# Written-out drain periods, logits by rows, 28 slot scatters a period and an earlier table load in a block-plus-experts kernel

## Chip, cores, metric

One Trainium2 chip, one core. The metric is the device time of one execution in microseconds (us). The kernel before has a median of 716.4 us in three runs (713.82, 716.87, 716.40).

## What is computed

Input x is 4 sequences of 1024 tokens of 256 floats. The output is x + mix(xn) + moe(xn), xn being the layer-normed x:

```python
h = layer_norm(xn); hh = time_shift(h)              # mix, first half
k, v, r = mixes of h and hh @ Wk.T, Wv.T, Wr.T
x1 = xn + sigmoid(r) * wkv(k, v) @ Wo.T
h = layer_norm(x1); hh = time_shift(h)              # mix, second half
kv = silu(mix @ Wkey.T) @ Wval.T                    # Wkey 1024x256
mix = x1 + sigmoid(mix @ Wcr.T) * kv
logits = xn @ gate_w.T                              # 8 experts, best 2 per token
moe = sum over the 2 experts of gain * ((silu(xn @ w1.T) * (xn @ w3.T)) @ w2.T)
```

## The kernel before

The 4096 tokens are 8 blocks of 512 (`NB`). Every engine has its program written by hand as a list of steps, and an engine runs its own list strictly in that order; steps of different engines meet only at semaphores. Matrix products are made from a high and a low part of each operand, three products in place of one.

**Stage 1** (blocks 0 and 1 of the mix among the first norms of all 8 blocks): `norm_spread`, `norm_out` (DVE), `norm_turn` (PE transposes), `norm_turned` (ACT). For the logits PE's `norm_gate(g)` (L1531) holds the gate weights (128x8) and moves the 512 tokens through, so they come out as 8x512; ACT's `gate_out` copies them, PE's `norm_back` (L1538) turns them back in four small transposes, ACT's `logits(g)` copies again.

**Stage 2**, periods p = 2 to 9. In period p the engines work on block n = p+1 (first half), a = p (second norm), c = p-1 (the 8 `keys(c, q)` L1553 and 8 `values(c, q)` L1647), f = p-2 (`gated_turn`, `finished`), and on expert e = p-1 (scaling and splitting its weights into fp16 halves; SP stores them in a scratch in HBM). A steady period is the same for p = 2 to 6; periods 7 and 8 are the drain, in which there is no new block n. The loop is one text with `if there(...)` for what a period lacks.

**Routing** runs beside stage 2: DVE finds the two experts and gains, `route_slots` (period 4) gives each token's two slots, and POOL scatters 64 times 128 pairs to `slot_scratch` (`put_slots`, L514), `PUT` = 24 in period 4, 24 in 5 and 16 in 6. POOL's list for a period is `mix_root(p)` (L498 to L506), the rstd that ACT's `second_norm(p)` (L647) waits for, and then that period's scatters. ACT's `table_in` (L616) waits until all 64 have landed and loads the table; the wait stands in ACT's own list, near the end of period 6. DVE's `route_rows` uses the table in period 7; then POOL gathers the first rows.

**Stage 3**: 71 tiles of 128 slots. SP loads the experts' halves back to SBUF (`load_expert`, L379, two DMAs of 768 KB each), as soon as in period 8 the buffers under them are free: it waits for w_st, m_wo, m_low[CMK] and m_acc, the last counted by DVE's `summed(a)` (L1240). PE: `up(i)` (L1786) and `down(i)` (L1797); the hidden rows are turned by a DMA transpose (`turn_hidden`, L431) between them. POOL gathers the rows and adds the results to the output (L559).

## Time and profile before

| what | us |
|---|---|
| median of three runs | 716.4 |
| the profiled execution's own time | 713.89 |
| its span, first to last instruction | 712.1 |
| PE / DVE / ACT / POOL busy in it | 650.8 / 470.8 / 430.7 / 326.6 |
| granted TensorE clock, mean | 0.98 |

Outside the span lie 1.8 us. PE is busy for 91% of the span. The chain that ended last is 55% PE, 15% POOL (12% the scatters of L514), 10% DVE and 7% DMA. A group of instructions is named by its line, its engine, its operation and the tiles it writes and reads; a bracket behind a row says how long the engine sat idle before it and which instruction released it.

### The profile page before, as it was taken

What the parts mean: (1) busy time and instruction counts of PE and PEld (TensorE: products, weight loads), DVE (VectorE), ACT (ScalarE), POOL (GpSimd) and SP (SyncE); (2) the same over time, 40 slices, a digit from 0 to 9 for tenths busy, and PEclk for the clock granted to TensorE, in tenths of its full rate; (3) what the DMA queues carried; (4) which work ended last, traced back from release to release, by engine and by line L of the source; (5) the groups of instructions that cost most, each with busy time, mean ns of one, the idle gap of its engine ahead of it and who ended that gap; (6) DMA issues with size and microseconds to landing.
All of it is one profiled execution on the core that took longest, in us unless ns stands there. A gap on an engine that the chain in (4) does not pass through costs nothing.

```text
span 712.1 us, 11947 instructions
## 1 busy us (share of the span) xinstructions
PE 650.8 (91%) x3402; PEld 450.3 (63%) x3403; DVE 470.8 (66%) x830; ACT 430.7 (60%) x684; POOL 326.6 (46%) x293
## 2 busy tenths in 40 slices
PE   2899999999999999994979989999999999999992
PEld 1555677887788888873867744555656555555561
DVE  6889998997999999784596743444444444443430
ACT  3648796996959789583564434454555555554541
POOL 6243100202007878885232005666665767666633
PEclk9999999999999999998989999999999999999997
DMA  8724213306042250705249999999999999999984
GB/s 316 238 75 135 92 30 111 126 9 259 0 179 89 76 191 1 267 1 181 64 55 283 418 273 144 147 168 158 166 164 169 163 163 171 161 170 145 185 118 59
DMA packets 155869, 105.39 MB, mean 148 GB/s; under 512 B 119504, under 2 KB 148432, under 8 KB 154544
## 3 DMA queue, kind: packets, MB, share of 16 engines
q1 hardware_dynamic: 139856, 86.03, 46.2%
q0 software_dynamic: 15680, 18.69, 19.3%
q8 instruction: 20, 0.33, 0.2%
q14 instruction: 25, 0.20, 0.1%
q10 hardware_dynamic: 288, 0.15, 0.1%
HBM read 47.93 MB, written 28.97 MB: 108 GB/s over the span
## 4 chain that ended last, share of the span: by engine, by line
PE 55%; POOL 15%; DVE 10%; DMA 7%; issue 7%; ACT 4%; POOLq 0%; ACTq 0%; DVEq 0%
PE ps L1786 22%; POOL slot_scratch L514 12%; PE ps L1797 11%; PE ps L1553 10%; PE ps L1647 7%; DMA out<-yb,slot_to 5%; PE ps L1601 2%; PE ps L1515 1%; PE ps L1531 1%; DMA htr<-hs 1%; DVE mixf_vc L1144 1%; POOL out L559 1%; POOL rstd L503 1%; PE ps L1621 1%; DVE skl L1006 1%
## 5 line engine op out<-in xcount | busy, mean ns | idle before, releaser
L1786 PE MATMUL ps<-ew,xt 128*128 x852 | 195.6, 379 | 0.0
L559 POOL DMA_INDIRECT out<-yb,slot_to x71 | 112.7, 1587 | 130.1 <-DMA out<-yb,slot_to 69.6
L1786 PEld LDWEIGHTS ps<-ew,xt 128*128 128x128 f16 x852 | 83.5, 98 | 86.5 <-issue 1.1
L1490 DVE SCALAR_TENSOR_TENSOR hh<-ps,gsc,sa 128x512 f32<-128x512 f32 x71 | 53.3, 751 | 127.8 <-ACT sa L917 120.4
L917 ACT ACTIVATE sa<-ps,unx 128x512 f32<-128x512 f32 x71 | 48.8, 687 | 110.6 <-PE ps L1786 110.5
L1797 PE MATMUL ps<-ew,htr 128*128 x852 | 106.6, 275 | 9.6 <-DMA htr<-hs 4.9
L1797 PEld LDWEIGHTS ps<-ew,htr 128*128 128x128 f16 x852 | 80.9, 98 | 42.0 <-issue 25.7
L514 POOL DMA_INDIRECT slot_scratch<-pay,slot x64 | 85.9, 1343 | 19.6 <-issue 19.6
L544 POOL DMA_INDIRECT xg<-xn_scratch,slot_from x71 | 75.6, 1065 | 35.2 <-DVE xs L1311 23.8
L498 POOL TENSOR_SCALAR rstd<-mv 128x4 f32<-128x4 f32 x8 | 6.8, 845 | 157.7 <-DVE mv L1233 157.5
L924 ACT ACTIVATE hs<-hh 128x512 f16<-128x512 f32 x71 | 44.7, 630 | 41.7 <-DVE hh L1490 36.0
L1496 DVE TENSOR_TENSOR hs<-hh,hs 128x512 f16<-128x512 f32 x71 | 49.3, 695 | 30.8 <-ACT hs L924 30.7
L1553 PE MATMUL ps<-chi,whi 128*128 128x512 f32 x160 | 66.4, 415 | 1.9 <-ACT tc L718 1.3
L1647 PE MATMUL ps<-skh,wval 128*128 128x512 f32 x128 | 52.4, 410 | 14.5 <-DVE skl L1006 14.4
L1553 PE MATMUL ps<-chi,wlo 128*128 128x512 f32 x160 | 63.6, 398 | 0.0
L1553 PE MATMUL ps<-clo,whi 128*128 128x512 f32 x160 | 63.5, 397 | 0.0
L1006 DVE TENSOR_TENSOR skl<-sk,skh 128x512 fp32r<-128x512 f32 x64 | 43.3, 687 | 20.8 <-ACT skh L733 20.3
L1647 PE MATMUL ps<-skl,wval 128*128 128x512 f32 x128 | 51.6, 403 | 0.0
L727 ACT ACTIVATE sk<-ps 128x512 f32<-128x512 f32 x64 | 36.9, 591 | 18.9 <-PE ps L1553 17.9
L733 ACT ACTIVATE skh<-sk 128x512 fp32r<-128x512 f32 x64 | 39.3, 630 | 10.3 <-DMA slot_scratch<-pay,slot 9.9
L1553 PE MATMUL ps<-fhi,whi 128*128 128x512 f32 x96 | 39.3, 409 | 1.9 <-DVE flo L1150 1.9
L1647 PEld LDWEIGHTS ps<-skh,wval 128*128 128x128 f32 x128 | 24.7, 193 | 22.6 <-DVE skl L1006 17.1
(200 smaller groups left out, 1180.4 us busy)
## 6 DMA issues: line engine op xcount, KB each, us to landing
stage<-wexp_in SPq DMA_DIRECT2D x8, 1536.0 KB
ew_scratch<-ew SPq DMA_DIRECT2D x14, 768.0 KB, 6.1
ew<-ew_scratch SPq DMA_DIRECT2D x14, 768.0 KB, 13.5
x<-x_in SPq DMA_DIRECT2D x8, 512.0 KB, 6.0
xx<-x_in SPq DMA_DIRECT2D x8, 512.0 KB, 3.6
out<-xx SPq DMA_DIRECT2D x8, 512.0 KB, 3.3
xn_scratch<-xq SPq DMA_DIRECT2D x6, 512.0 KB, 3.3
xn<-xn_scratch SPq DMA_DIRECT2D x6, 512.0 KB, 4.4
```

What stands on the lines that cost most here:

```text
L514: pool.indirect_dma_start(out=slot_d, out_offset=rows_of(slot, i), in_=pay[:, 2 * i:2 * i + 2], in_offset=None).then_inc(*r_sc.one)
L544: pool.indirect_dma_start(out=xg[i % GR][:], out_offset=None, in_=xn_d, in_offset=rows_of(slot_from, i)).then_inc(*e_g[i % GR].one)
L559: pool.indirect_dma_start(out=out, out_offset=rows_of(slot_to, i), in_=yb[i % YR][:], in_offset=None, compute_op=ALU.add).then_inc(*e_add[ ...
L917: act.activation(sa[i % 2][:], ps[:, UP[i % 2][0], :], ACT.Silu, scale=unx[:, i:i + 1]).then_inc(*e_sa.one)
L924: act.activation(hs[i % 2][:, 0:F], hh[i % 2][:], ACT.Copy).then_inc(*e_hhi.one)
L1006: dve.tensor_tensor(skl[n % SK][:], sk[n % SK][:], skh[n % SK][:].bitcast(F32), ALU.subtract).then_inc(*m_skl.one)
L1490: dve.scalar_tensor_tensor(hh[i % 2][:], ps[:, UP[i % 2][1], :], gsc[:, i:i + 1], sa[i % 2][:], ALU.mult, ALU.mult).then_inc(*e_h.one)
L1496: dve.tensor_tensor(hs[i % 2][:, F:2 * F], hh[i % 2][:], hs[i % 2][:, 0:F], ALU.subtract).then_inc(*e_hlo.one)
L1553: last = pe.matmul(ps[:, bank, :], ww[:, a:a + P], t[:, c, :], start=(c == 0 and i == 0), stop=(c == HC - 1 and i == 2))
L1647: last = pe.matmul(ps[:, m, :], w, t[r][:], start=(q == 0 and i == 0), stop=(q == KQ - 1 and i == 2))
L1786: last = pe.matmul(ps[:, bank, :], xt[v % XR][:, t, :], ew[:, bass.ds(off + (part + w + c * F), F)], start=(c == 0 and n == 0), stop=(c == ...
L1797: last = pe.matmul(ps[:, DOWN[v % 4], 0:H], htr[v % HR][:, t, :], ew[:, bass.ds(off + (part + W2 + k * H), H)], start=(k == 0 and n == 0), ...
```

## The change

The logits are computed with the tokens' block as the held operand and the gate weights (8 columns) as the moved one, 8 small matmuls per block, straight into rows of one PSUM bank; one copy at the end fetches all of them. Step lists of stage 1 and of the steady period are in another order. The steady loop ends after period 6, and the drain of periods 7 and 8 is written out step by step on ACT, DVE and PE. `PUT` is 28 (28, 28 and 8). `table_in` stands earlier in ACT's list of period 6, and `route_rows` at the end of DVE's period 6. Expert 4 is loaded in period 7. Left out below are the lists of stage 1 save their start, and waits that only name more of the same semaphores.

```diff
-            EARLY = 6
+            EARLY, SOON = 6, 4
...
+                if p == NB - 1:
+                    sp.wait_ge(*m_r.at(NB))
+                    sp.wait_ge(*m_low[MR].at(NB))
+                    load_expert(SOON)
...
                 if p == NB:
 
                     sp.wait_ge(*w_st.at(2 * (E - 1)))
@@ -406,6 +408,8 @@
                     sp.wait_ge(*m_low[CMK].at(NB))
                     sp.wait_ge(*m_acc.at(NB))
                     for e in range(EARLY):
+                        if e == SOON:
+                            continue
                         if e == EARLY - 1:
                             sp.wait_ge(*r_slots.at(1))
                         load_expert(e)
...
-            PUT = 24
+            PUT = 28
             for p in range(1, NB):
...
-            def gate_out(g):
-                act.wait_ge(*a_gt.at(g + 1))
-                need(act, a_tr, g)
-                act.activation(lgt[:], ps[0:E, 6, :], ACT.Copy).then_inc(*a_lc.one)
-
-            def logits(g):
-                act.wait_ge(*a_tr.at(g + 1))
-                act.activation(logit[:, g * BJ:(g + 1) * BJ, :],
-                               ps[:, 7, 0:BJ * E].rearrange("p (a b) -> p a b", a=BJ), ACT.Copy).then_inc(*a_lg.one)
+            def logits():
+                act.wait_ge(*a_gt.at(NB))
+                act.activation(logit[:, :, :].rearrange("p a b -> p (a b)"), ps[:, 6, 0:NJ * E], ACT.Copy).then_inc(*a_lg.one)
...
+            for p in range(2, NB - 1):
                 n, a, c, e = p + 1, p, p - 1, p - 1
...
                 if there(e):
                     expert_squares(e)
                 if there(c):
+                    key(c, 2)
                     key_high(c, 1)
-                    key(c, 2)
-                if there(n):
-                    high_k(n)
                 if there(a):
                     second_norm(a)
                 if there(n):
+                    high_k(n)
+                if there(c):
+                    key(c, 3)
+                if there(n):
                     high_v(n)
                 if there(c):
-                    key(c, 3)
+                    key(c, 4)
+                if there(e):
+                    expert_high(e, 0)
+                if there(c):
                     key_high(c, 2)
                 if there(e):
-                    expert_high(e, 0)
+                    expert_high(e, 1)
+                if p == NB - 2:
+                    table_in()
+                if there(e):
+                    expert_high(e, 2)
                 if there(a):
                     turned(1, h2t, a, LG2, LB2)
                 if there(c):
-                    key(c, 4)
                     key_high(c, 3)
-                if there(e):
-                    expert_high(e, 1)
-                    expert_high(e, 2)
-                if there(c):
+                    key(c, 5)
...
                 if there(n):
                     deltas(n)
...
                 if there(c):
                     key(c, 7)
-                if p == NB - 2:
-                    table_in()
-                if there(c):
                     key_high(c, 7)
-                if p in (1, 2):
-                    route_exp(p - 1)
                 if there(n):
                     receptance(n)
                 if there(a):
                     high_ck(a)
+                if p in (1, 2):
+                    route_exp(p - 1)
+
+            expert_squares(6)
+            gates(6)
...
+            key(6, 4)
+            first_high()
+            key_high(6, 4)
...
+            key_high(6, 7)
+            high_cr(7)
+            high_ck(7)
+            gates(7)
...
                     route_experts()
                 if p == 2:
                     route_pick(1)
-                    route_both()
-                if p == NB:
-                    late_scales()
-                if p == 2:
-                    route_gain(0)
-                if p == NB - 1:
-                    route_rows()
+                if there(a):
+                    residual(a)
+                if p == 3:
+                    route_gain(1)
                 if p == 4:
                     route_slots()
-                if there(a):
-                    residual(a)
-                if there(f):
-                    finished(f)
+                if p == 2:
+                    route_both()
+                    route_gain(0)
                 if there(a):
                     second_spread(a)
                 if there(n):
                     shift_one(n)
+                if there(f):
+                    finished(f)
                 if there(c):
                     key_low(c, 0)
-                if there(n):
-                    mix_k(n)
                 if p == 3:
...
...
                     low(CMR, a, clo[1], chi[1])
+                    summed(a)
+                if there(c):
...
+                    weighted(n)
+                if there(c):
+                    key_low(c, 7)
                 if there(a):
                     mix_ck(a)
-                if there(e):
-                    expert_low(e, 2)
-                if there(n):
-                    weighted(n)
-                if there(c):
-                    key_low(c, 7)
-                if there(a):
-                    summed(a)
                 if there(n):
                     received(n)
-                if p == NB - 1:
-                    first_low()
+                if p == NB - 2:
+                    route_rows()
...
+            finished(5)
+            expert_top(6)
+            expert_scale(6)
+            early_scales()
+            key_low(6, 0)
+            key_low(6, 1)
+            shift_two(7)
+            key_low(6, 2)
+            expert_low(6, 0)
...
+            key_low(6, 6)
+            first_low()
+            expert_low(6, 2)
+            key_low(6, 7)
+            low(CMR, 7, clo[1], chi[1])
+            mix_ck(7)
+            gated(6)
+            low_ck(7)
+            late_scales()
+            key_low(7, 0)
+            finished(6)
+            key_low(7, 1)
...
+            key_low(7, 5)
+            scales(E - 1)
+            key_low(7, 6)
+            key_low(7, 7)
+            expert_low(7, 1)
+            summed(7)
+            expert_low(7, 2)
+            gated(7)
+            finished(7)
...
-                need(pe, a_lc, g)
-                for c in range(HC):
-                    last = pe.matmul(ps[0:E, 6, :], gw[:, c, :], gt[g % 2][:, c, :], start=(c == 0), stop=(c == HC - 1))
+                for j in range(BJ):
+                    n = g * BJ + j
+                    for c in range(HC):
+                        last = pe.matmul(ps[:, 6, n * E:(n + 1) * E], gt[g % 2][:, c, j * P:(j + 1) * P], gw[:, c, :],
+                                         start=(c == 0), stop=(c == HC - 1))
                 last.then_inc(*a_gt.one)
-
-            def norm_back(g):
-                pe.wait_ge(*a_lc.at(g + 1))
-                need(pe, a_lg, g)
-                for j in range(BJ):
-                    last = pe.transpose(ps[:, 7, j * E:(j + 1) * E], lgt[0:E, j * P:(j + 1) * P], id32[0:E, 0:E])
-                last.then_inc(*a_tr.one)
...
+            first_turn(0)
             norm_turn(0)
-            first_turn(0)
             norm_turn(1)
+            key_product(0)
+            value_product(0)
             norm_gate(0)
-            key_product(0)
+            receptance_product(0)
...
+                if there(a):
+                    out_product(a)
                 if there(f):
                     gated_turn(f)
-                if there(a):
-                    out_product(a)
-                if there(c):
-                    keys(c, 0)
+                if there(c):
+                    gate_product(c)
                 if there(n):
                     first_turn(n)
+                if there(c):
+                    keys(c, 0)
+                    keys(c, 1)
                 if p == 3:
                     route_counts()
                 if there(c):
-                    keys(c, 1)
                     keys(c, 2)
                     keys(c, 3)
...
                     expert_sums(e)
                 if there(c):
                     keys(c, 4)
-                    values(c, 1)
                 if there(a):
                     second_turn(a)
+                if there(c):
+                    values(c, 1)
+                    keys(c, 5)
                 if there(n):
                     key_product(n)
                 if there(c):
-                    keys(c, 5)
+                    keys(c, 6)
                     values(c, 2)
-                    keys(c, 6)
                 if there(n):
                     value_product(n)
                 if there(c):
+                    keys(c, 7)
                     values(c, 3)
-                    keys(c, 7)
+                    values(c, 4)
+                    values(c, 5)
                 if there(n):
                     receptance_product(n)
                 if there(c):
-                    values(c, 4)
-                    values(c, 5)
                     values(c, 6)
                     values(c, 7)
+
+            out_product(7)
+            gate_product(6)
+            gated_turn(5)
+            expert_sums(6)
+            keys(6, 0)
+            keys(6, 1)
+            keys(6, 2)
...
```

## Rows read from the trace of the kernel before

**Rows 1.** Stretches: length, busy PE, PEld, DVE, ACT, POOL, clock, DMA share, GB/s

```profile
10.00:120.00 110.00, 98.35 (x435) 67.68 (x436) 98.97 (x184) 81.22 (x114) 26.30 (x34) 0.98 0.36 124
...
246.00:287.00 41.00, 40.92 (x197) 33.52 (x197) 38.78 (x67) 33.18 (x46) 33.53 (x28) 1.00 0.33 116
```

**Rows 2.** Timeline of PE: start, us, line, operation, count, idle time before and releaser

```profile
247.68 1.04 PE L1621 MATMUL ps<-id,tc 128*128 128x128 f32 x8
...
264.24 1.03 PE L1515 MATMUL ps<-id,hn 128*128 128x128 f32 x8
...
288.70 1.04 PE L1621 MATMUL ps<-id,tc 128*128 128x128 f32 x8
...
336.38 0.79 PE L1647 MATMUL ps<-skh,wval 128*128 128x512 f32 x1 [8.99 <-DVE skl L1006]
...
363.91 0.80 PE L1647 MATMUL ps<-skh,wval 128*128 128x512 f32 x1 [4.06 <-DVE skl L1006]
```

**Rows 3.** The chain that ended last, pieces on PE: start, us, what

```profile
204.13 2.78 PE ps L1553 x12
...
339.31 2.83 PE ps L1553 x12
...
343.01 3.46 PE ps L1601 x16
346.46 5.57 PE ps L1553 x24
...
363.91 2.93 PE ps L1647 x6
...
378.13 2.09 PE ps L1553 x9
```

**Rows 4.** Timeline of POOL in periods 4 to 6

```profile
219.96 1.82 POOL L514 DMA_INDIRECT slot_scratch<-pay,slot  x1 [0.51 <-issue]
...
257.48 0.96 POOL L514 DMA_INDIRECT slot_scratch<-pay,slot  x1 [0.30 <-issue]
...
261.30 0.28 POOL L506 TENSOR_TENSOR nmr<-nmr,rstd 128x4 f32<-128x4 f32 x1
261.96 1.08 POOL L514 DMA_INDIRECT slot_scratch<-pay,slot  x1 [0.38 <-issue]
...
274.42 4.38 POOL L514 DMA_INDIRECT slot_scratch<-pay,slot  x1 [0.30 <-issue]
...
331.09 0.96 POOL L514 DMA_INDIRECT slot_scratch<-pay,slot  x1 [0.31 <-issue]
```

**Rows 5.** Timeline of ACT in period 6

```profile
304.79 2.08 ACT L647 ACTIVATE hn<-xn,nmr,rstd 128x256 f32<-128x256 f32 x4 [2.17 <-POOL nmr L506]
...
334.97 0.63 ACT L733 ACTIVATE skh<-sk 128x512 fp32r<-128x512 f32 x1 [9.86 <-DMA slot_scratch<-pay,slot]
```

**Rows 6.** Timelines of DVE and of SP's queue at the experts' loads

```profile
375.42 1.22 DVE L1240 TENSOR_TENSOR xx<-xx,xn 128x1024 f32<-128x1024 f32 x1
...
386.97 18.34 SPq L379 DMA_DIRECT2D ew<-ew_scratch  x14
```

**Rows 7.** The chain at the start of the expert stage

```profile
407.21 2.63 PE ps L1786 x12
...
414.06 7.33 DMA htr<-hs
...
421.53 2.74 PE ps L1797 x12
```

**Rows 8.** The same view of two stretches around the experts' loads

```profile
398.00:402.00 4.00, 4.00 (x19) 3.23 (x18) 3.75 (x10) 3.03 (x6) 0.00 (x0) 1.00 1.02 421
...
418.00:422.00 4.00, 1.13 (x7) 0.49 (x5) 0.00 (x0) 0.53 (x1) 0.00 (x0) 0.90 1.30 160
```

**Rows 9.** Groups by line and shape: busy us, mean ns of one, idle before

```profile
L1531 PE MATMUL ps<-gt,gw 128*8 128x512 f32 x32 | 16.3, 634 | 0.8 <-ACT lgt L602 0.8
...
L1042 DVE TENSOR_TENSOR sheet<-m,logit 128x256 f32<-128x256 f32 x2 | 0.9, 426 | 0.1
```

More of the change, by code:

```diff
@@ L808, in _ @@
+            expert_squares(0)
             high_ck(0)
+            gates(0)
             first_norm(2)
-            expert_squares(0)
-            gates(0)
+            key(0, 0)
             turned(0, ht, 2, LG1, LB1)
-            key(0, 0)
             key(0, 1)
             key_high(0, 0)
+            expert_high(0, 0)
+            high_k(2)
+            key(0, 2)
+            key_high(0, 1)
+            key_high(0, 2)
             second_norm(1)
-            key_high(0, 1)
-            key(0, 2)
@@ L819, in _ @@
-            high_k(2)
-            expert_high(0, 0)
             key(0, 3)
-            key(0, 4)
-            expert_high(0, 1)
-            key_high(0, 2)
-            key_high(0, 3)
-            turned(1, h2t, 1, LG2, LB2)
             high_v(2)
             deltas(2)
+            high_r(2)
+            turned(1, h2t, 1, LG2, LB2)
+            key(0, 4)
+            key_high(0, 3)
+            expert_high(0, 1)
             key_high(0, 4)
-            high_r(2)
             key(0, 5)
             weightings(2)
+            key(0, 6)
@@ L911, in _ @@
                     high_ck(a)
+                if p in (1, 2):
+                    route_exp(p - 1)
+            expert_squares(6)
+            gates(6)
+            second_norm(7)
+            key(6, 0)
+            key_high(6, 0)
+            expert_high(6, 0)
+            key(6, 1)
+            key(6, 2)
+            key_high(6, 1)
+            key(6, 3)
+            expert_high(6, 1)
+            key_high(6, 2)
+            turned(1, h2t, 7, LG2, LB2)
+            key_high(6, 3)
+            key(6, 4)
+            first_high()
+            key_high(6, 4)
+            key(6, 5)
+            key_high(6, 5)
+            key(6, 6)
+            key_high(6, 6)
+            key(6, 7)
+            expert_high(6, 2)
+            key_high(6, 7)
+            high_cr(7)
+            high_ck(7)
+            gates(7)
+            key(7, 0)
+            key_high(7, 0)
+            key(7, 1)
+            key_high(7, 1)
+            key(7, 2)
+            expert_squares(7)
+            key_high(7, 2)
+            key(7, 3)
+            key(7, 4)
+            key_high(7, 3)
+            expert_high(7, 0)
+            key(7, 5)
+            expert_high(7, 1)
+            key_high(7, 4)
+            key_high(7, 5)
+            expert_high(7, 2)
+            key(7, 6)
+            key_high(7, 6)
+            key(7, 7)
+            key_high(7, 7)
             def silu_act(i):
@@ L1457, in _ @@
                 if there(c):
-                    key_low(c, 4)
-                if there(e):
-                    expert_low(e, 1)
-                if there(a):
-                    low(CMR, a, clo[1], chi[1])
+                    key_low(c, 3)
                 if there(n):
@@ L1759, in _ @@
                 if there(c):
-                    values(c, 4)
-                    values(c, 5)
                     values(c, 6)
                     values(c, 7)
+            out_product(7)
[5 more added lines that the diff above has]
+            keys(6, 2)
+            second_turn(7)
+            keys(6, 3)
+            keys(6, 4)
+            keys(6, 5)
+            values(6, 0)
+            values(6, 1)
+            keys(6, 6)
+            values(6, 2)
+            values(6, 3)
+            keys(6, 7)
+            values(6, 4)
+            values(6, 5)
+            values(6, 6)
+            values(6, 7)
+            gate_product(7)
+            gated_turn(6)
+            keys(7, 0)
+            keys(7, 1)
+            keys(7, 2)
+            keys(7, 3)
+            values(7, 0)
+            keys(7, 4)
+            expert_sums(7)
+            keys(7, 5)
+            values(7, 1)
+            keys(7, 6)
+            values(7, 2)
+            values(7, 3)
+            keys(7, 7)
+            values(7, 4)
+            values(7, 5)
+            values(7, 6)
+            values(7, 7)
             def weights_of(i):
```

243 lines of the change are left out of this document (112 added, 131 removed).

## The prediction

> **What bounds the kernel now.** I first read busy time by stretch: between 246 and 287 us, one steady period, PE is busy 40.92 of 41.00 us [rows 1], so a steady period is PE's work and a new order can't shorten it, only break it. Before that, from 10 to 120 us, PE is busy 98.4 of 110 us and DVE 99.0 [rows 1]: both have some 11 us of idle time to give. I then looked for PE's idle time in its timeline. Stage 2 has two large stalls: 8.99 us before 336.38 and 4.06 us before 363.91, both waiting for DVE's `key_low` (L1006) [rows 2]. Last I went back to what released them. The first is ACT's `table_in`: the copy behind it sat 9.86 us for the scatters [rows 5]. The second is DVE, which makes `early_scales` ahead of the key parts that PE wants. Stage 3 opens with a third hole: `up(0)` at 407.21, `down(0)` only at 421.53, with 7.33 us of DMA transpose between [rows 7].
>
> For the sums I call the end of a period's last value product S. It is where a gate product of 2.78 us begins, at 204.13 (S4), 339.31 (S7) and 378.13 (S8) [rows 3], and 2.8 us ahead of the gated turn, at 244.9 (S5) and 285.9 (S6) [rows 2]. So periods 4, 5, 6 and 7 last 40.8, 41.0, 53.4 and 38.8 us.
>
> **POOL has no slack from 220 us on, and this is where the change bites.** The scatters begin at 219.96, 15.8 after S4. The 24th starts at 257.48, `mix_root(5)` ends at 261.6 and the next scatter follows at 261.96; the 64th starts at 331.09 [rows 4]. The 24 of period 4 take 38.5 us, 1.60 each, though the quick ones take 0.96 with a gap of 0.30, that is 1.26; single ones reach 4.38 [rows 4]. No order of 24 or 28 changes when the 64th is done: the same 64 scatters and the same two roots lie between. What changes is who waits.
>
> *Period 5.* Four more scatters at 1.26 push `mix_root(5)` by 5.0 us: nmr(5) comes at 266.6, S5+21.7, instead of S5+16.7; `second_norm` takes 2.08 [rows 5], so PE's `second_turn(5)` can start at S5+23.9. In the new list of PE it stands behind out product 3.46 [rows 3], gated turn and first turn 0.9 each (eight transposes, pace of [rows 2]), gate product 2.8, four keys 5.57, a value and a fifth key 2.8 together [rows 3], and the expert sums, some 1.3: S5+17.7. Before, it ran at 264.24, S5+19.3, with no wait [rows 2]. PE therefore stands 6 us where it stood none; ACT's next copies are behind the same step. **+6 us** (4 to 8).
>
> *Period 6.* The second lot of 28 puts `mix_root(6)` at about S6+18.5, hn(6) at S6+24.5: 6.8 us of stall. Then ACT reaches `table_in` after high_k, two keys, high_v, two expert halves and a key half, 6 us later, S6+30. The 8 scatters left begin at S6+22.7 and need 10 us at the quick pace and 17 as the first eight of period 6 did, and some 2.5 to land: S6+35 to S6+42, I take 39. ACT is held 9 us as before, but now with `expert_high(5, 2)` and `turned` of the second half behind it, which `value_product(7)` waits for. PE gets there at S6+33.8 and goes on at S6+42: 8.2 us. With 1.3 for the lower granted clock behind two stalls (the first value after the 4.06 us stall took 2.93 us [rows 3] where one takes 1.4; in the stretch with the hole at 418 us the granted clock is 0.90 of the 2.4 GHz level [rows 8]) and 1.2 because S7 now hangs on ACT's backlog, the period is 41.0 + 6.8 + 8.2 + 2.5 = 58.5 against 53.4: **+5 us** (2 to 8). So moving the table's load ahead doesn't remove the wait; it moves it to a place with less cover.
>
> **Drain.** `early_scales` (6.3 us, from the expert scale to the key part at 363.2) now precedes all key parts of period 7, and PE has its sums and three keys first, a second turn and three more keys: 18 us of cover. The 4.06 us go, and the slow clock behind them (2.93 for 1.4, then some 1.5 more). Against that, `out_product(7)` now opens the period and must wait for `received(7)`, about 1.2. 38.8 becomes 33.8: **-5 us** (-7 to -3).
>
> **The experts' loads.** Expert 4's pair goes out in period 7, where DMA is idle; I cost that at nothing, the cover being the 20 us before SP's next store. The other six are loaded behind a wait for m_acc = 8, which is DVE's `summed(7)`. That ran at 375.42, before S8, and the loads began at 386.97, S8+8.8 [rows 6]. In the written-out list `summed(7)` stands behind `key_low(7, 7)` and `expert_low(7, 1)`, near the end of period 8. Key 7 of block 7 leaves PE at S8+23.1 (2.8 + 0.9 + 1.3 wait for the gates + eight keys, four values, one sums); copy, split and the expert's part bring `summed(7)` to S8+27.5, **19 us later**. From then 6 x 1.57 MB at 421 GB/s [rows 8] take 22.4 us and end near S8+50.4. Before, 7 x 1.57 MB ended at 418.2, where the stretch falls to 160 GB/s [rows 8], S8+40.1, and htr landed 3.2 us later though issued at 414.06 [rows 7]. If transposes go on waiting for the loads, `down(0)` starts at S8+53.7 instead of S8+43.4: **+10.3 us** (+1.5 to +13). The low end is that only expert 0 is waited for: it lands at S8+33, four ups of 2.6 and a turn end at S8+44.9. Behind the waiting SP stand out's last stores and every `turn_hidden`; PE waits for them.
>
> **Stage 1 and periods 2 to 4.** 16 gate matmul pairs (32 records, four in 1.9 us, 15.0 in sum; 16.3 busy [rows 9]) and 32 small transposes (2.8) become 128 records that each hold 128x128 and move 8 columns. Nearest rows: 8 transposes in 1.04 [rows 2] give 0.13 each, 16.6 in all; 16 of 256 columns in 3.46 [rows 3] give 0.22, 27.7; below, nothing if the loads hide. That is -18 to +10 us of PE time, but DVE's idle 11 us [rows 1] cap a gain; ACT loses 15 copies. I take the first row, 1.2 us less, and 1.8 for the shorter chain: **-3** (-11 to +3). The Trainium skill (TensorE: Matmul & The Clock Gate, LDWEIGHTS) has a load cost its columns over 1.2 GHz, an estimate of 0.107 us for 128: 13.7 for the 128 of them, 4 less than the old way; the sum would be -6 in place of -3, and no row here shows such a pair.
>
> In period 2 fourteen routing steps of 0.43 [rows 9] now lie between `residual(2)` and `second_spread(2)`, 6.2 us on the path to `key_low(1, 0)`, which PE wants at S+13.8 and gets at S+15.8; in period 3 `route_bases` precedes both mixes. The wait it had before is partly gone. **+2.5** (0 to 5). In periods 2 to 6 `out_product` and `keys(c, 0)` follow their inputs with under a microsecond to spare: **+1** (0 to 3).
>
> **Sum.** -3 + 2.5 + 1 + 6 + 5 - 5 + 10.3 = +16.8 on 713.9: **730.7 us**. The profiled execution lies 2.5 below the median and within the runs; I leave the number. Stage 3 from `down(0)` on is the same work, one tile in 4 us.
>
> **Rivals.**
> A, the other side: **the scatters keep their quick pace**. They were slow only at certain places of DVE's list, and that list is new. The point: `second_turn(5)` doesn't wait if 28 scatters end by S5+12.4, 37.6 us after they begin, 1.34 each; and the table is in before ACT asks (S6+24.4) if 64 take no more than 1.27 each. At 1.26 both stalls go, and also the old 8.99 with its slow clock and the lateness of hn(6), 12 us: 713.9 - 3 + 2.5 + 1 - 12 - 5 + 10.3 = 707.7. Against it: 1.60 in the row, and DVE does the same operations. The skill (SBUF — State Buffer, Who interferes with whom) has only DVE's copies, casts and tensor_scalar hold the port that descriptors need, not tensor_tensor. By that rule these periods, nearly bare of such operations, would have no slow scatter, and rival A's time comes out; the 4.38 us one [rows 4] ran beside the tensor_tensors of `low` and `key_low`, so the trace speaks against the rule here. Chance 0.12.
> B: **the transposes pass the loads**: the experts' term is +2.5, 722.9. Speaking for it: htr's own DMA was issued when 4 us of loads were left, so one case can't tell. The skill (DMA: Bandwidth & Descriptors, Queues, rings and completion order) has descriptors of one ring consumed in order, which gives my 730.7. Chance 0.14.
> C: A and B together, 700: 0.03.
> D: **more than I count**: the gate at 0.22 a record, or each period's opening stalls by a microsecond or two more: 741 or more, 0.08.
> E: the early load and the routing do what they say but stage 1 gains its cap, 722: within my range, and mixtures of a faster POOL that end between 712 and 720: 0.06.
> Mine: 0.57, 724 to 738.
>
> **How the numbers follow.** Range 712 to 740: it leaves out A, C and D's upper end. About 0.5%, 3.6 us, is what a measurement of this kernel can tell from no change; from 716.4 that is 712.8 to 720.0. Faster 0.15 (A, C), same 0.08 (E's mixtures and the low tail of B), slower 0.77.
>
> **What would show it.** Right: PE idle before L1515 on ACT's hn some 6 us in periods 5 and 6 each, ACT idle some 9 us on slot_scratch in the middle of period 6 with PE waiting at the value product, no stall on `key_low` in period 7, the first pair of L379 in period 7 and the other twelve only when the last value products run, and a hole of 4 us before `up(0)` and 9 before `down(0)`. Wrong: scatters at 1.26, hn(5) without wait; `up(0)` directly behind the last value product; htr landing while DMA still runs at 420 GB/s. Steady periods other than 41 us would fault the claim that order can't shorten them.

## The result, and the profile after

The changed kernel takes 722.5 us (median of 4 runs, 721.79 to 723.24), the kernel before 716.0 us beside it (713.82 to 716.87): a ratio of 1.0096 with a 95% interval of 1.0069 to 1.0122. That is slower, by some 6.5 us where I had forecast 14. The profiled executions are 723.07 us (span 721.1) and 713.9 (span 712.1): +9.0 us to account for.

I placed the same marks in both traces. For the changed kernel they are in its timeline of PE (start, us, then idle time and releaser in brackets) and in the chain:

```profile
249.26 3.71 PE L1660 MATMUL ps<-wout,av 128*128 128x256 f32 x16
268.37 1.09 PE L1580 MATMUL ps<-id,hn 128*128 128x128 f32 x8 [0.41 <-ACT hn L645]
291.60 3.72 PE L1660 MATMUL ps<-wout,av 128*128 128x256 f32 x16
314.23 1.97 PE L1580 MATMUL ps<-id,hn 128*128 128x128 f32 x8 [4.13 <-ACT hn L645]
327.19 0.47 PE L1612 MATMUL ps<-fhi,whi 128*128 128x512 f32 x1 [0.81 <-ACT h2t L657]
360.80 0.47 PE L1706 MATMUL ps<-skh,wval 128*128 128x512 f32 x1 [0.20 <-DVE skl L1037]
```

```profile
342.38 3.73 PE ps L1660 x16
...
377.35 2.79 PE ps L1612 x12
...
433.48 2.74 PE ps L1890 x12
```

The first and third lines open periods 5 and 6, the chain's three are S7, S8 and `down(0)`. They answer to [rows 2, 3, 7]. S7 is the end of the last value product, 0.3 us ahead of the chain's 342.38. The shift of each mark against before, and what my sum had put there:

| mark | before, us | after, us | shift | forecast |
|---|---|---|---|---|
| S2, end of stage 1 | 118.7 | 121.0 | +2.3 | -3 |
| S4 | 204.1 | 207.4 | +3.3 | -0.5 |
| S5 | 244.9 | 249.3 | +4.4 | about 0 |
| S6 | 285.9 | 291.6 | +5.7 | +6.5 |
| S7 | 339.3 | 342.1 | +2.8 | +11.5 |
| S8 | 378.1 | 377.3 | -0.8 | +6.5 |
| `down(0)` | 421.5 | 433.5 | +12.0 | +16.8 |
| end of span | 712.1 | 721.1 | +9.0 | +16.8 |

The old stall of 8.99 us is gone and the hand-over to the experts (S8 to `down(0)`) takes 12.8 us more. Periods 5 and 6 together gained where I had them lose 11. The steady stretch is no longer quite full: PE 40.02 of 41 us, where it was 40.92 [rows 1].

The stretches (length, busy PE, PEld, DVE, ACT, POOL, granted clock, DMA share, GB/s), with 10 to 120 us first, which answers to [rows 1], and the last four for [rows 8]:

```profile
10.00:120.00 110.00, 97.65 (x488) 83.12 (x489) 96.29 (x182) 75.88 (x98) 29.32 (x34) 0.88 0.36 120
...
50.00:60.00 10.00, 8.79 (x38) 8.14 (x37) 6.89 (x10) 7.34 (x10) 3.05 (x3) 0.50 0.61 208
...
408.00:412.00 4.00, 0.25 (x1) 0.21 (x2) 0.00 (x0) 0.00 (x0) 0.00 (x0) 0.61 1.03 426
412.00:416.00 4.00, 4.00 (x11) 1.46 (x10) 0.00 (x0) 0.00 (x0) 0.00 (x0) 0.54 1.01 416
...
424.00:428.00 4.00, 1.09 (x6) 0.29 (x3) 0.34 (x2) 0.00 (x0) 0.00 (x0) 1.00 1.03 421
428.00:432.00 4.00, 0.00 (x0) 0.00 (x0) 0.00 (x0) 0.00 (x0) 0.00 (x0) 0.67 1.08 288
```

In 10 to 120 us the mean clock fell from 0.98 to 0.88, and from 50 to 60 us it is 0.50, the 1.2 GHz level. From 408 to 432 us DMA runs full, and PE stands for most of 408 to 412 and 424 to 432 us. The chain there, with DVE's and SP's timelines, which answer to [rows 6, 7]:

```profile
403.71 1.22 DVE L1273 TENSOR_TENSOR xx<-xx,xn 128x1024 f32<-128x1024 f32 x1
```

```profile
354.49 0.95 SPq L377 DMA_DIRECT2D ew<-ew_scratch  x2
...
405.02 6.20 SPq L377 DMA_DIRECT2D ew<-ew_scratch  x12
...
420.66 8.70 SPq L435 DMA_TRANSPOSE htr<-hs  x1
```

```profile
355.63 11.45 DMA xg<-xn_scratch,slot_from
...
405.39 6.18 DMA ew<-ew_scratch
...
420.66 12.69 DMA htr<-hs
```

`summed(7)` runs at 403.71 and releases the twelve loads. `up(0)` waits 6.18 us for expert 0, and `down(0)` 12.69 us for a transpose that stands behind the rest.

POOL's and ACT's timelines, for [rows 4, 5]:

```profile
262.24 0.96 POOL L518 DMA_INDIRECT slot_scratch<-pay,slot  x1 [0.30 <-issue]
266.00 0.20 POOL L510 TENSOR_TENSOR nmr<-nmr,rstd 128x4 f32<-128x4 f32 x1
266.66 1.08 POOL L518 DMA_INDIRECT slot_scratch<-pay,slot  x1 [0.46 <-issue]
280.06 6.84 POOL L518 DMA_INDIRECT slot_scratch<-pay,slot  x1 [0.30 <-issue]
...
322.07 0.96 POOL L518 DMA_INDIRECT slot_scratch<-pay,slot  x1 [0.31 <-issue]
```

```profile
312.10 2.07 ACT L645 ACTIVATE hn<-xn,nmr,rstd 128x256 f32<-128x256 f32 x4 [4.59 <-POOL nmr L510]
324.56 1.15 ACT L757 ACTIVATE ew<-stage,scl 128x1024 f16<-128x1024 f32 x1 [4.93 <-DMA slot_scratch<-pay,slot]
```

The first 28 scatters began at 222.4 and ended at 263.2, 40.8 us, 1.46 each and not the 1.60 that I had read from the kernel before. The 64th starts at 322.07 and not at 331.09. The scatter of 6.84 us stands in this profile alone. In e1, e6, e7, e10 and e14 below, whose POOL does the same steps in period 5, none takes over 2.04 us there, and PE waits 0.6 to 0.9 us for `hn(6)` in place of 4.13. Of these, e1, e6, e7 and e10 keep the table's load where the change put it, and there PE waits 3.5 to 3.6 us at the value product in place of 0.81. e1's timeline of PE:

```profile
311.19 1.09 PE L1580 MATMUL ps<-id,hn 128*128 128x128 f32 x8 [0.69 <-ACT hn L645]
324.15 0.51 PE L1612 MATMUL ps<-fhi,whi 128*128 128x512 f32 x1 [3.56 <-ACT h2t L657]
```

### The profile page after: what moved, and what is told of

Same layout as the page of the kernel before. It is cut to its first block, busy times and chain, and to the rows that moved or that the text cites. A ratio compares the mean times of both kernels' runs of the same rounds, so it can differ in the third digit from the quotient of the medians.

```text
span 721.1 us, 12045 instructions
## 1 busy us (share of the span) xinstructions
PE 656.0 (91%) x3466; PEld 467.1 (65%) x3467; DVE 472.4 (66%) x830; ACT 428.1 (59%) x669; POOL 313.2 (43%) x293
## 4 chain that ended last, share of the span: by engine, by line
PE 50%; DVE 15%; POOL 13%; DMA 10%; issue 6%; ACT 4%; POOLq 0%; ACTq 0%; SPq 0%; DVEq 0%
PE ps L1879 22%; PE ps L1890 11%; POOL slot_scratch L518 10%; PE ps L1612 8%; DMA out<-yb,slot_to 5%; PE ps L1660 3%; PE ps L1706 2%; PE ps L1580 2%; PE ps L1596 2%; DMA htr<-hs 2%; DVE skl L1037 2%; DVE mixf_vc L1175 2%; DMA xg<-xn_scratch,slot_from 2%; DVE ew L1312 1%; DVE flo L1181 1%
## 5 line engine op out<-in xcount | busy, mean ns | idle before, releaser
L518 POOL DMA_INDIRECT slot_scratch<-pay,slot x64 | 76.1, 1188 | 20.0 <-issue 20.0
L502 POOL TENSOR_SCALAR rstd<-mv 128x4 f32<-128x4 f32 x8 | 4.9, 606 | 172.8 <-DVE mv L1266 172.6
L1561 DVE TENSOR_TENSOR hs<-hh,hs 128x512 f16<-128x512 f32 x71 | 49.2, 693 | 35.7 <-ACT hs L955 35.5
L1612 PE MATMUL ps<-flo,whi 128*128 128x512 f32 x96 | 39.5, 412 | 0.0
```

The source lines that it names most:

```text
L518: pool.indirect_dma_start(out=slot_d, out_offset=rows_of(slot, i), in_=pay[:, 2 * i:2 * i + 2], in_offset=None).then_inc(*r_sc.one)
L1561: dve.tensor_tensor(hs[i % 2][:, F:2 * F], hh[i % 2][:], hs[i % 2][:, 0:F], ALU.subtract).then_inc(*e_hlo.one)
L1612: last = pe.matmul(ps[:, bank, :], ww[:, a:a + P], t[:, c, :], start=(c == 0 and i == 0), stop=(c == HC - 1 and i == 2))
```

## The experiments

**1. The late sum, undone and done alone.** `e1_summed_early` is the changed kernel, `e2_before_summed_late` the kernel before, with one step of DVE's list moved each:

```diff
# e1: list of the drain periods
             key_low(6, 6)
+            summed(7)
             first_low()
...
             expert_low(7, 1)
-            summed(7)
# e2: the loop
-                if there(a):
+                if there(a) and a < NB - 1:
                     summed(a)
+                if p == NB:
+                    summed(NB - 1)
```

> The changed kernel (median 722.5 us) with one line moved: VectorE's summed(7) stands ahead of the last block's first low parts, as in the kernel before, and no longer behind the last squared key. Theory 1 (the late sum holds the expert loads): the eleven expert loads start some 15 to 18 us sooner than at 405.02 us of the span, the stall on their data (6.18 and 4.70 us in the changed kernel) and TensorE's wait of 10.6 us for the turned tokens at the first down product go or shrink to a few us, and the time falls by 8 to 13 us, to 710 to 714 us. Rival (the end of the drain is set by the last VectorE work of block 7 and by the router's chain, and the loads only fill the wait): the loads start sooner too, but the first down product stays within 3 us of 433.5 us, and the time is 719 to 722 us.

Measured: 708.2 us, ratio to the kernel before 0.9908 (0.9876 to 0.9940), 14.3 us less than the changed kernel.

> The kernel before (716.0 us) with one line moved: VectorE's summed(7) stands behind the last block's last low part of the squared key, as in the changed kernel. The mirror of e1_summed_early. Theory 1: the expert loads start some 18 us later than at about 387 us, and the time rises by 8 to 13 us, to 724 to 729 us. Rival: the loads have room, and it stays at 716 to 719 us.

Measured: 732.3 us, ratio 1.0246 (1.0213 to 1.0280), +16.3. Both are beyond the upper end of theory 1, and the rivals are out. SP's timeline and the chain of e1:

```profile
385.99 18.09 SPq L377 DMA_DIRECT2D ew<-ew_scratch  x12
```

```profile
411.24 4.45 DMA htr<-hs
...
416.63 1.50 PE ps L1890 x12
```

and the chain of e2:

```profile
406.31 5.99 DMA ew<-ew_scratch
...
421.86 17.46 DMA htr<-hs
```

With the sum early the loads start 19 us sooner (385.99 for 405.02) and `up(0)` follows the last value product at once. The first transpose lands in 4.45 us; with seven pairs behind a late sum in 17.46. So one step moved by hand to the end of a list is worth 14 to 16 us. Not all of e1's 14.3 comes from it for certain: in e1's profile S7 already lies 2.2 us sooner than in the changed kernel's, ahead of anything that the step touches, and the scatter of 6.84 us is missing there. But the hand-over itself shrinks from 56.1 to 41.0 us, and in e2, where S7 and S8 stay within 0.5 us of the kernel before, it grows from 43.4 to 61.8. It is the whole loss and more: without it the change as a whole would be a gain of 0.9%.

**2. Expert 4's load.** `e7_expert4_late` takes the early load out of the changed kernel; `e10` does so with `summed(7)` early.

```diff
-                    load_expert(SOON)
...
-                        if e == SOON:
-                            continue
```

> The changed kernel (722.5 us) with expert 4's two loads back among the other early experts. Theory 1 (behind summed(7) the bytes of the expert loads are on the path that ends last, at about 421 GB/s, with the turned tokens behind them): 1.57 MB more in that stretch are 3.7 us, so 725 to 727 us. Rival (the stretch behind summed(7) is bound by the router's chain on GpSimd and by what follows it): 722 to 723 us.

Measured: 723.4 us, ratio 1.0096 (1.0068 to 1.0125), no difference from the changed kernel. That reads like the rival, but its marks say otherwise. From S8 to `down(0)` it needs 59.6 us (372.4 to 432.0) where the changed kernel needs 56.1: +3.5, as theory 1 had it. Period 7 gives 3.0 us of it back, 32.3 us (340.1 to 372.4) for 35.3, and S7 lies 2.0 us sooner without the scatter of 6.84 us. The early load had a price that I had not seen. POOL's first gathers of token rows (`xg`) are issued as it runs. The last line of the view of `xg` between 345 and 420 us, first of the changed kernel, then of e7, then of the kernel before:

```profile
DMA to landing us min/median/max: 5.9/11.1/11.4
```

```profile
DMA to landing us min/median/max: 6.1/7.5/7.9
```

```profile
DMA to landing us min/median/max: 3.4/4.5/5.3
```

In the changed kernel ACT's copy of these rows waits 2.9 us, and the key copies that the value products need are behind it: the 11.45 us in the chain above. The other profiles bear it out: the gathers' median is 10.0 to 11.1 us in all four with the early load at this place (changed kernel, e1, e4, e6) and 6.9 and 7.5 us in e10 and e7, which have the same lists without it.

> The changed kernel with both: summed(7) early (as e1_summed_early, 708.2 us) and expert 4's loads back among the others (as e7_expert4_late, 723.4 us). In the traces the first gathers of token rows land in 11.1 us behind expert 4's early load and in 7.5 us without it, and ScalarE's copy of them waits 2.9 us. Theory 1 (the early load costs some 3 us in the drain's first period by the gathers behind which ScalarE's queue stands, and saves 3.7 us of bytes later, which e7_expert4_late gives back one for the other; with summed(7) early the bytes are no longer on the path): 703.5 to 706.5 us, and the gathers land in about 7.5 us. Rival 1 (the bytes are on the path there too, since the turned tokens still wait behind the loads): 708 to 709 us. Rival 2 (the early load saves more than it costs): 710 to 712 us.

Measured: 708.0 us, ratio 0.9867 (0.9839 to 0.9896). I missed; this is rival 1. Against e1 its S8 is 2.8 us sooner and `down(0)` no sooner (416.57 for 416.63): the bytes, and the transposes behind them, set `down(0)` here as well. Its period 7 takes 33.0 us for e1's 35.7. The times show no worth of the early load in either order.

**3. The scatters and the table.** Four kernels ask what the number of scatters, their order and the table's place are worth.

```diff
# e4: changed kernel            # e15: kernel before
-            PUT = 28           -            PUT = 24
+            PUT = 24           +            PUT = 28
# e8: kernel before, `key_low` (L1006) and `low` (L1150)
-                dve.tensor_tensor(dst[:], mixf[AT[m]][:], hi[:].bitcast(F32), ALU.subtract)
+                dve.scalar_tensor_tensor(dst[:], mixf[AT[m]][:], 1.0, hi[:].bitcast(F32), ALU.mult, ALU.subtract)
# e9: kernel before, ACT's loop; DVE's route_rows goes behind second_spread alike
+                if p == NB - 1:
+                    table_in()
...
-                if p == NB - 2:
-                    table_in()
```

> The changed kernel (722.5 us) with 24 instead of 28 slot scatters in periods 4 and 5, and 16 instead of 8 in period 6. Theory 1 (as my prediction had it: the four further scatters hold the factors of the next block's norm, and cost 5 to 6 us in period 5 and as much in period 6): 713 to 717 us. Theory 2 (as the trace has it: at 1.46 us a scatter the factors of block 5 come in time and those of block 6 cost a wait of 4.1 us, and the 28 pay for themselves in period 6, where with 24 the table's load would wait for some 5 us more): 720 to 724 us, no stall at the start of period 6, and a longer wait of ScalarE ahead of the table's load.

Measured: 723.8 us, ratio 1.0109 (1.0065 to 1.0153). Theory 2. PE has no wait for `hn` over 0.6 us left, and ACT waits longer for the table, which PE's value product at 324 us pays with 7.4 us. From S5 to S7 that makes 92.9 us, 92.8 in the changed kernel's profile and 90.1 in e1, without the long scatter. The medians, 1.3 us apart with overlapping intervals, can't tell 24 from 28. The timeline of ACT:

```profile
321.35 1.15 ACT L757 ACTIVATE ew<-stage,scl 128x1024 f16<-128x1024 f32 x1 [9.22 <-DMA slot_scratch<-pay,slot]
```

> The kernel before (716.0 us) with 28 instead of 24 slot scatters a period and nothing else. My prediction worked the cost of the four further scatters out from this kernel's rows (24 in 38.5 us, 1.60 each, one of 4.36 us among them), while in the changed kernel's order of VectorE 28 took 40.8 us, 1.46 each, and cost 0.4 us in period 5. It tells whether the step failed by its method or by the order. Theory 1 (the method holds for this order): the factors of block 5 come 5 us later, TensorE waits some 4 us for ScalarE's hn ahead of second_turn(5) and as much or more in period 6, and the wait of 8.99 us behind the last scatters shrinks by as much, since the 64th comes no later: 715 to 718 us, with the waits moved. Theory 2 (the scatters have slack in this order too): no wait over 2 us at second_turn(5), the 8.99 us within 1 us of what they were, and 715 to 717 us as well. The time can't tell the two apart, the waits in the profile can. Rival (waits add up, since the last scatters don't come sooner for it): 719 to 724 us.

Measured: 716.4 us, ratio 1.0007 (0.9996 to 1.0019). Theory 1, in the waits too (timeline of PE):

```profile
269.70 1.97 PE L1515 MATMUL ps<-id,hn 128*128 128x128 f32 x8 [5.88 <-ACT hn L647]
316.31 1.09 PE L1515 MATMUL ps<-id,hn 128*128 128x128 f32 x8 [3.81 <-ACT hn L647]
```

In the old order four further scatters cost 5.88 us at `second_turn(5)`, the +6 of my prediction, and 3.81 in period 6; the stall of 8.99 us is gone. In the new order the same number costs 0.41 and, without the single scatter of 6.84 us, 0.6 to 0.9. For the old list the term for period 5 was right. The claim behind period 6 wasn't, not even there: with the count alone changed the 64th scatter starts at 324.97 and not at 331.09, 6.1 us sooner. The timeline of POOL in e15 ends so:

```profile
324.97 1.62 POOL L514 DMA_INDIRECT slot_scratch<-pay,slot  x1 [0.30 <-issue]
```

It has two scatters of 4.36 us or so in place of three, and shorter pauses. Period 5 becomes 7.7 us longer, period 6 6.6 us shorter, and S7 comes 0.5 us later: moving four scatters ahead is nearly free in the sum, where I had priced it, with the table's new place, at 11 us.

> The kernel before (716.0 us) with VectorE's subtractions of two tiles for the low parts of the shared key and of the mixes (skl, flo and the others) written as scalar-times-tensor-minus-tensor, with the same values. It tells what sets the pace of the slot scatters, which in the kernel before take 1.26 us where VectorE does mostly other things and 1.5 us and more elsewhere, the last of a period up to 4.38 us. Theory 1 (those subtractions, with two tensor operands and no scalar, hold GpSimd's making of descriptors): scatters at about 1.26 us throughout, none over 2 us, and 711 to 714 us. Rival (any VectorE work over two tiles does it alike, or the waits lie in the DMA queue): pace and long ones as before, and 715 to 718 us.

Measured: 715.4 us, ratio 0.9985 (0.9966 to 1.0004). The rival: the scatters take 86.0 us of POOL (85.9 before), and the slow ones stand where they stood. POOL's timeline of e8, to be laid beside the 4.38 of [rows 4]:

```profile
274.07 4.36 POOL L514 DMA_INDIRECT slot_scratch<-pay,slot  x1 [0.30 <-issue]
```

The form of the subtraction doesn't matter. What does go with the long scatters is the order: every kernel with the old steady periods (before, e2, e5, e8, e9, e12) has three scatters of 4.36 us or so, e15 two, and of those with the new periods e1, e4, e6, e7, e10 and e14 have none over 2.04 us. The changed kernel's own profile has one of 6.84 us that e1 and e7, with the same steps in that period, don't show. Where the one of [rows 4] is slow, DMA moves 0 or 1 GB/s (0.01 of its share from 274 to 279 us), so hardly any transfer runs that it could wait for; DVE works without a gap through it, `clo`, `flo`, `skl` twice, and it ends in the mix that follows. The Trainium skill (SBUF — State Buffer, Who interferes with whom) has an operation of VectorE with two inputs in SBUF contend only with what GpSimd reads; both forms are such an operation, so e8 doesn't decide whether that is the hold. What holds a scatter stays open.

> The kernel before (716.0 us) with ScalarE's load of the table moved behind the gates of the next period, and VectorE's placing of the token rows behind second_spread of the next, and nothing else. It measures what a later place of the load is worth by itself, without 28 scatters and without the written out periods. Theory 1 (the stall of 8.99 us of TensorE at 327 us, with the lower clock behind it, was the load's wait for the last scatters, and nothing else is late there): 704 to 708 us. Rival (the later load lengthens the start of the last periods by as much, since the gathers of token rows start later): 714 to 718 us.

Measured: 705.6 us, ratio 0.9841 (0.9806 to 0.9876). Theory 1: the wait goes, and the later rows cost little.

> The changed kernel with summed(7) early and expert 4 late (e10, 708.0 us), and with the table's load moved behind the gates of block 6 and the token rows behind second_spread of block 7, as in e9_before_table_late. There the later load gave 10.7 us. In e10 TensorE waits 3.6 us for ScalarE ahead of the value product at 324 us, behind the load's wait. Theory 1 (in the changed kernel 28 scatters a period had removed most of the load's stall already, and some 3.6 us are left to gain): 704 to 706 us. Rival 1 (nothing is left: the later start of the token rows costs the drain period as much): 707.5 to 709 us. Rival 2 (the later load is worth 10 us here too): 697 to 700 us.

Measured: 704.8 us, ratio 0.9866 (0.9826 to 0.9906), 3.2 us under e10. Theory 1 by the median, but as ratios to the kernel before, e10's 0.9867 and 0.9866 are the same, so the time doesn't show the 3 us. The marks do: S7 is 5.6 us sooner than in e10, S8, `down(0)` and the end of the span 3.0 to 3.9. The change moved the load *ahead* into period 6, between halves of an expert; one period *later* it has no wait at all. Its trace has the value product at 324 us without a stall.

**4. The first stage.** `e5` gives the kernel before the row logits alone, `e6` gives the changed kernel the old first stage: logits by experts and the old lists up to period 2.

```diff
# e5, PE; ACT's copies become one, norm_back goes
-                for c in range(HC):
-                    last = pe.matmul(ps[0:E, 6, :], gw[:, c, :], gt[g % 2][:, c, :], ...)
+                for j in range(BJ):
+                    n = g * BJ + j
+                    for c in range(HC):
+                        last = pe.matmul(ps[:, 6, n * E:(n + 1) * E], gt[g % 2][:, c, j * P:(j + 1) * P], gw[:, c, :], ...)
# e6, PE's list as an example
-            first_turn(0)
             norm_turn(0)
+            first_turn(0)
```

> The kernel before (716.0 us) with the logits by rows (128 small matmuls that stream 8 columns each, one copy by ScalarE at the end), in the order of the kernel before otherwise. In the changed kernel the granted clock of 50 to 60 us fell from 1.00 to 0.50, and the second period's end came 2.3 us later in place of my forecast of 3 us sooner. Theory 1 (the small matmuls, with waits around them, let the granted clock fall, and that costs what the copies had given): low clock (under 0.9 in the mean of 10 to 120 us) here too, and 717 to 720 us. Rival (the clock fell because of the new order of the first stage, not because of the form of the logits): clock near 0.98 as in the kernel before, and 711 to 715 us, since 14 small copies of ScalarE and 32 transposes of TensorE are gone.

Measured: 716.6 us, ratio 1.0018 (1.0000 to 1.0036). Between the two: the mean clock of 10 to 120 us is 0.95, S2 and S5 come 2.2 us later, and between nothing and 2.6 us reach the time. The gain that the rival wants is out.

> The changed kernel (722.5 us) with the first stage of the kernel before: its logits by experts with the copies and turns back, and its order of the engines' work up to the start of the third period. The steady and last periods stay as changed. My prediction took 3 us off for the new stage; the traces have its end 2.3 us later than before, at a mean granted clock of 0.88 against 0.98, and the kernel before with the row logits alone had the end of its fifth period 2.6 us later. Theory 1 (the new stage costs about 2 to 3 us): 719.0 to 720.5 us, mean clock of 10 to 120 us again near 0.98. Theory 2 (as predicted, it gives 3 us): 725 to 726 us. Rival (the time lost there is made up by waits that shrink later): 722 to 723 us.

Measured: 720.2 us, ratio 1.0054 (1.0027 to 1.0080). Theory 1: 2.3 us less than the changed kernel, about what the mark S2 had lost. The two intervals overlap a little, so the size is uncertain; in the marks, S2 lies between 117.9 and 119.1 us in the seven profiles with the old logits and between 119.2 and 121.7 in the seven with the new. The stretch of e6:

```profile
10.00:120.00 110.00, 98.42 (x433) 67.38 (x434) 98.79 (x185) 82.74 (x118) 25.91 (x33) 0.98 0.36 122
```

The clock is back at 0.98. The matmuls' own price I had nearly right. The changed kernel's timeline of PE, 16 of them at the full clock, and 16 in the slow stretch:

```profile
40.63 1.85 PE L1596 MATMUL ps<-gw,gt 128*128 128x8 f32 x16
45.95 2.59 PE L1596 MATMUL ps<-gw,gt 128*128 128x8 f32 x16 [1.67 <-ACT gt L601]
51.54 1.94 PE L1580 MATMUL ps<-id,xq 128*128 128x128 f32 x8 [1.21 <-ACT gt L601]
53.27 3.42 PE L1596 MATMUL ps<-gw,gt 128*128 128x8 f32 x16
```

1.85 / 16 is 0.116 us each, 14.8 for 128, under the 16.6 that I had taken from transposes. The slow stretch adds 0.7 and 1.6, and everything else in it runs at half pace: eight turns take 1.94 where eight take 1.04 at the full clock [rows 2].

**5. The best of both.** `e12` is the kernel before up to period 6, then the changed kernel's written-out drain with the table's load behind `gates(6)`, the rows behind `second_spread(7)`, `summed(7)` early, 24 scatters a period and no early load.

```diff
# kernel before, ACT's list; DVE's and PE's likewise
-            for p in range(2, NB + 2):
+            for p in range(2, NB - 1):
...
+            expert_squares(6)
+            gates(6)
+            table_in()
+            second_norm(7)
+            key(6, 0)
```

> A combination: the kernel before up to the sixth period (its first stage, its logits, its steady periods, 24 slot scatters a period, expert 4's load among the others), with the changed kernel's written out drain periods, in which the table's load stands behind the gates of block 6, the token rows behind second_spread of block 7, and summed(7) ahead of the first low parts. The sum on e9_before_table_late (705.6 us, drain period 7 of 39.1 us): the written out period took 32.4 us in e7_expert4_late, so 6 to 7 us less there: 698 to 701 us, if the first down product comes with it. Rival (with the table so late its gathers end the drain period, so that the new order gives nothing on top of the later table): 704 to 706 us.

Measured: 703.1 us, ratio 0.9830 (0.9807 to 0.9853). It beats both kernels, and lands between the two expectations: period 7 takes 35.9 us (S7 329.7, S8 365.6), 3 less than in e9 and 3.5 more than the 32.4 of e7. With the table so late its rows' scales come in the first keys (PE waits 1.47 and 1.11 us), so the written-out drain gives half of what it could. The changed kernel's 722.5, less 14.3 (e1), 0.2 (e10), 3.2 (e14) and 2.3 (e6), is 702.5. That this comes out near 703.1 shows less than it seems to: e12 has the old steady lists and 24 scatters besides, which no run sets against the new ones with all else equal.

## Why the prediction was wrong in its size

*The late sum: right in its mechanism, and a little too small.* I had `summed(7)` at S8+27.5 and the loads' end at S8+50.4; it ran at S8+26.4, and the rate falls between 428 and 432 us, S8+51 to +55. The hand-over took 56.1 us, 12.7 more than before, against 10.3. e1 puts its worth in the time at 14.3, e2 at 16.3. I had compared with the 43.4 us of before; with one pair loaded already e1 needs only 41.0. The transposes did wait for the loads: rival B is out. The Trainium skill (DMA: Bandwidth & Descriptors, Queues, rings and completion order) has descriptors of one ring consumed in order; the waits of 4.45, 12.69 and 17.46 us agree with it.

***The four further scatters: the step that failed.*** "No order of 24 or 28 changes when the 64th is done", and +6 and +5 us for periods 5 and 6. From S5 to S7 the shift is -1.6 us and not +11. The 64th comes 9.0 us sooner, though the first starts 2.5 us later. Of the 11.5 us that the row of 64 is shorter, 4.3 are long scatters (three of 4.36 us against one of 6.84, each counted above 0.96), most of the rest is that the others take 1.10 us on average and not 1.19.

In period 5 PE waited 0.41 (forecast 6.2). Only half of the 5.8 us between them is the scatters' pace: from the first scatter to `nmr(5)` it took 43.8 us and not 46.6. The other half lies in what surrounds them: the scatters begin at S4+15.0 and not +15.8, period 4 lasts 41.8 us and not 40.8, and PE reaches the turn at S5+18.7 and not +17.7.

In period 6 PE waited 4.13 for `hn(6)` (forecast 6.8) and 0.81 at the value product (8.2); ACT waited 4.93 for the table (9). Without the one scatter of 6.84 us it is 0.69 and 3.56 (e1). So a wait did move with the table's load, to the place that I had named, but 3.6 us of it and not 8.2. The claim that the 64th can't come sooner fails in both lists, by 9.0 us here and by 6.1 in e15. Rival A was half true: the two waits of period 6 shrank from 15 us to between 4.3 and 4.9 and the old 8.99 went, but part of the load's wait stayed.

*Expert 4 at no cost: wrong, and without effect on the sum.* "DMA is idle" overlooked POOL's gathers, issued 3 us ahead of the load and after; e7 puts the price at 3.0 us in period 7 (e10 against e1: 2.7) and the gain at 3.5 behind it.

*Stage 1: wrong sign.* I took 3 us off, by fewer copies of ACT. It cost 2.3 by S2 and by e6's median. The clock wasn't in my sum, nor the short waits of PE for `gt` and `flo` in the new order (2.94, 2.06, 1.67 and 1.21 twice). e5, with the new logits in the old lists, has S2 at 120.9, as late as the changed kernel's: the form of the logits is enough for the shift. What the new order of stage 1 does by itself wasn't run.

*The drain: right in size.* Forecast -5, with no stall at `key_low`. The shift from S7 to S8 is -3.6, the stall 0.20; without expert 4's load in its way e7 had 32.3 us, which would be -6.5.

*Periods 2 to 4.* Forecast +2.5 and part of +1: S2 to S4 moved by +1.0, and S4 to S5 by 1.1. The steady periods between stalls, 41.0 us before, are 41.7 to 42.2 us in the profiles with the new lists, so the order did lengthen them; my +1 was for all of periods 2 to 6.

*The experts' stage.* I had no difference from `down(0)` on; it took 287.6 us for 290.6. In the fourteen profiles it lies between 287.6 and 291.0 and doesn't follow the start of `down(0)` (e1 289.8 from 416.6, e6 291.0 from 428.1). Why it differs stays open.

Of the 7.8 us between forecast and profile, the scatters' term makes 12.6 too much, the first stage 5.3 too little, and the hand-over 2.4 too little; the small terms and the last stage make up the rest. That 722.5 lies inside my range is in part luck: errors of opposite sign cancel.

## What to carry to other kernels

When an in-order list is rewritten, look for each step that another queue waits for and ask where it now stands: here one add of 1.2 us, moved behind the last keys, held 9.4 MB of loads and cost 14 us, while the rest of the rewrite gained. A pace read beside one order of instructions isn't a property of the transfer, and neither is the end of a row of them: price it at both ends before it carries two terms of a sum. And an early load is free only if nothing on any other queue wants the DMA engines in that stretch; a wait for a table is better moved to a place where its data have long landed than to one with less behind it.

## What the runs showed of the hardware that I had not expected

- The granted clock was 0.50 from 50 to 60 us with PE "busy" 8.79 of 10 us, in a stretch with matmuls that move 8 columns each among the turns, behind two waits of 1.67 and 1.21 us. With the old logits and the old lists (e6) it is 1.00 in the same 10 us at 8.93 busy. Old lists with the new logits (e5) have 0.83 there.
- A single indirect DMA can occupy GpSimd's queue for 4.36 or 6.84 us in place of 0.96 with the DMA engines nearly idle (a share of 0.01 and 0.04). With the old order of VectorE's steps it comes back in each of periods 4 to 6 at the same length (4.38, 4.36, 4.37 and 4.36 us in before, e8, e2 and e12), with the new one it was there in one profile of seven; and it doesn't depend on whether the subtractions are written as two-operand or as three-operand instructions.
- Transfers of token rows, 128 rows each, land in 4.5 us (median) in the kernel before, in 7.5 us in e7's order and in 11.1 us in the same order beside a load of 1.5 MB.
